# Loading the second pass's matrix in row pieces over all partitions

**Trace summary.** The page is one execution under the profiler, slowest core; times in us unless marked ns, Lnnn a source line. Parts: engine busy times, 40 slices in busy tenths (PEclk is TensorE's granted clock), DMA queues, the critical chain, the costliest instruction groups (busy, mean ns, idle before and its releaser), DMA issues.

```text
span 966.1 us, 16608 instructions
## 1 busy us (share of the span) xinstructions
PE 831.3 (86%) x6662; PEld 576.6 (60%) x6662; DVE 402.0 (42%) x357; ACT 213.3 (22%) x382; POOL 100.0 (10%) x182
## 2 busy tenths in 40 slices
PE   5889999999999999999999999987666757666665
PEld 4667677777777677767777677844344434343343
DVE  1232232322132323232322663687565565656554
ACT  1332322332233222333323244110000000000000
POOL 3120000000000000000000452021111111111112
PEclk9999999999999999999999998699988887888897
DMA  8999999898989999999995543999999999999991
GB/s 254 282 266 261 273 271 272 253 282 261 279 251 253 298 249 293 241 283 250 275 255 111 110 94 70 241 331 324 325 320 266 295 298 260 302 282 290 288 290 24
DMA packets 173943, 244.55 MB, mean 253 GB/s; under 512 B 20204, under 2 KB 81748, under 8 KB 173908
## 3 DMA queue, kind: packets, MB, share of 16 engines
q1 hardware_dynamic: 119152, 175.84, 66.5%
q10 hardware_dynamic: 54756, 68.22, 26.5%
HBM read 242.72 MB, written 1.31 MB: 253 GB/s over the span
## 4 chain that ended last, share of the span: by engine, by line
PE 61%; DMA 23%; SPq 9%; DVE 3%; issue 2%; ACT 1%; POOL 1%; ACTq 0%; POOLq 0%; DVEq 0%
DMA raw<-in_adj_dram 22%; PE ps L803 18%; PE ps L774 17%; PE ps L759 13%; SPq L238 6%; PE ps L935 3%; DVE tt L716 2%; PE ps L785 2%; PE ps L904 2%; SPq L332 1%; DMA rawq<-in_adj_dram 1%; PE ps L867 1%; PE ps L880 1%; SPq L318 1%; PE ps L872 1%
## 5 line engine op out<-in xcount | busy, mean ns | idle before, releaser
L935 PE MATMUL ps<-tt,Zm 128*64 128x256 f32 x1600 | 222.8, 438 | 109.2 <-DVE tt L716 108.3
L716 DVE STREAM_TRANSPOSE tt<-raw 128x2560 f32<-128x2560 f32 x80 | 222.6, 2823 | 132.9 <-DMA raw<-in_adj_dram 117.1
L935 PEld LDWEIGHTS ps<-tt,Zm 128*64 128x64 f32 x1600 | 135.0, 158 | 190.6 <-issue 101.7
L600 DVE TENSOR_TENSOR hT<-hT,ps 128x512 f32<-128x512 f32 x100 | 68.8, 688 | 337.4 <-PE ps L803 337.4
L392 ACT COPY AT<-ps 128x1024 f32<-128x1024 f32 x140 | 134.8, 1015 | 286.7 <-PE ps L803 286.3
L774 PE MATMUL ps<-raw,E 128*64 128x256 f32 x1600 | 190.8, 383 | 0.0
L774 PEld LDWEIGHTS ps<-raw,E 128*64 128x64 f32 x1600 | 114.1, 138 | 58.1 <-issue 2.6
L759 PE MATMUL ps<-ident,raw 128*128 128x128 f32 x1120 | 139.0, 278 | 0.0
L759 PEld LDWEIGHTS ps<-ident,raw 128*128 128x128 f32 x1120 | 122.3, 142 | 24.7 <-issue 24.2
L803 PE MATMUL ps<-AT,y 128*64 128x256 f32 x1120 | 136.3, 385 | 0.0
L803 PEld LDWEIGHTS ps<-AT,y 128*64 128x64 f32 x1120 | 74.3, 136 | 41.6 <-issue 10.5
(11 more groups left out here) (82 smaller groups left out, 370.4 us busy)
## 6 DMA issues: line engine op xcount, KB each, us to landing
raw<-in_adj_dram SPq DMA_DIRECT2D x100, 1024.0 KB, 9.3
raw<-in_adj_dram SPq DMA_DIRECT2D x80, 640.0 KB, 25.8
raw<-in_adj_dram ACTq DMA_DIRECT2D x80, 640.0 KB, 16.0
rawq<-in_adj_dram ACTq DMA_DIRECT2D x120, 128.0 KB, 6.1
rawq<-in_adj_dram SPq DMA_DIRECT2D x120, 128.0 KB, 7.6
out_dram<-X SPq DMA_DIRECT2D x20, 64.0 KB, 26.1
X<-in_x_dram SPq DMA_DIRECT2D x1, 512.0 KB, 9.7
X<-in_x_dram SPq DMA_DIRECT2D x1, 384.0 KB, 11.1
```

The lines of the kernel that those rows point to most:

```text
L600: dve.tensor_tensor(cols, cols, ps[:, BANK_P2 + g % 2, :], ALU.add).then_inc(h_added, 1)
L716: dve.transpose(tt[:, v % TBUF, :, :].rearrange("p j (b r) -> p j b r", r=BLK), blocks).then_inc(tt_made, 1)
L935: ins = pe.matmul(acc(m)[half:half + D, :], Zm[:, k, :], tt[:, v % TBUF, i, :], start=(k < 2), stop=(k >= SETS - 2))
```

**Starting point.**

| what | value |
|---|---|
| runs, us | 965.26, 968.53, 969.04 (median 968.53) |
| profiled execution, us | 967.94, span 966.1 |
| busy, share of the span | PE 86%, DVE 42%, ACT 22%, POOL 10% |
| L716, the second pass's transposes | 80, 222.6 us busy, 132.9 us idle before them, 117.1 of it for `raw` |
| L935, the second pass's products | 1600, 222.8 us busy, 109.2 us idle before them, 108.3 of it for `tt` |
| loads of the second pass | 80 by SyncE, 25.8 us to landing; 80 by ScalarE, 16.0 us to landing |
| DMA over the span | 244.55 MB, mean 253 GB/s |

**Computes.**

```python
# layer 1
u = par_u[0] * par_u[1] * (diag_u[:, None] * ego_u @ W_u) + ego_u      # first 2048 rows
i = par_i[0] * par_i[1] * (diag_i[:, None] * ego_i @ W_i) + ego_i      # other 3072 rows
e = concatenate([u, i])
h = adj @ (adj.T @ e)
out = (h - mean(h)) * rsqrt(var(h) + eps) * gamma + beta + x
x = layernorm(x + out)
# layer 2
hid = tanh(concatenate([x, t]) @ W1 + b1)
XB = x @ B.T
out = hid @ W2 + b2 + adj @ XB - sum(adj, axis=1) * XB
x = layernorm(x + out)
```

**Modification.** A piece is now 128 whole rows. Its columns are cut in 16 parts of 320; a part lies on 8 partitions, each of which holds 16 rows of it. One transfer loads the piece: even pieces by SyncE, odd ones by ScalarE. A set of 128 columns is one stretch of 32 columns from each of four parts. A step of VectorE transposes 1,024 elements per partition of one piece; its output is written with a stride of 16 elements, so that a set's rows lie in two runs of 128. There are five slots; the first one is also the room of `xS`, so that the piece for it waits for the products that make `Zm`. A slot comes free only with the last step of its group. `tt` has four buffers.

```diff
+PROWS = ROWS2 // PIECES
+PARTS = 16
+RI = P // PARTS
+RB = PROWS // RI
+PW = N // PARTS
+U = PARTS // Q
+NJ = PW // BLK
-SLOTS = 4
-TJ = 10
-TPP = SETS_P // TJ
-TBUF = 3
+SLOTS = 5
+TJ = 2
+TPG = NJ // TJ
+TBUF = 4
...
-            xS = sb("xS", [D, SETS, Q, BLK], scope=second)
-            raw2 = sb("raw2", [P, SLOTS, RB, QW], scope=second)
-            tt = sb("tt", [P, TBUF, TJ, ROWS2], scope=second)
+            raw2 = sb("raw2", [P, SLOTS, RB, PW], scope=second)
+            tt = sb("tt", [P, TBUF, TJ, PIECES, BLK, RB], scope=second)
...
+        xS = raw2[0:D, 0, :, :].rearrange("k b c -> k (b c)").rearrange("k (j u q c) -> k j u q c", u=U, q=Q, c=BLK)
+
+        def slot_of(n):
+
+            return (n + 1) % SLOTS
...
-        def quarter(n, q):
-
-            m, c = n // PIECES, n % PIECES
-            rows = adj[m * ROWS2:(m + 1) * ROWS2, (c * Q + q) * QW:(c * Q + q + 1) * QW]
-            return rows.rearrange("(b r) c -> r b c", r=BLK)
-
-        def load_quarter(eng, n, q, landed):
-            eng.dma_start(raw2[q * BLK:(q + 1) * BLK, n % SLOTS, :, :], quarter(n, q)).then_inc(landed, 16)
+        def load_piece(eng, n):
+
+            wait_slot(eng, n)
+            rows = adj[n * PROWS:(n + 1) * PROWS, :].rearrange("r (s c) -> s r c", s=PARTS)
+            eng.dma_start(raw2[:, slot_of(n), :, :], rows).then_inc(raw2_in[slot_of(n)], 16)
...
             if n >= SLOTS:
-                eng.wait_ge(tt_made, TPP * (n - SLOTS + 1))
+                m, c = divmod(n - SLOTS, PIECES)
+                eng.wait_ge(tt_made, PIECES * TPG * m + PIECES * (TPG - 1) + c + 1)
+            elif n == SLOTS - 1:
+                eng.wait_ge(zm_mm, SETS // ZB)
...
             for n in range(PIECES * NG2):
-                wait_slot(sp, n)
-                for q in (0, 1):
-                    load_quarter(sp, n, q, raw2_sp[n % SLOTS])
+                if n % PIECES == 0:
+                    load_piece(sp, n)
...
-            for n in range(SLOTS):
-                load_piece(n)
+            for n in range(1, SLOTS, PIECES):
+                load_piece(act, n)
...
             for m in range(2, NG2):
-                for c in range(PIECES):
-                    load_piece(m * PIECES + c)
+                load_piece(act, m * PIECES + 1)
                 finish(m - 2)
...
-            for n in range(PIECES * NG2):
-                slot = n % SLOTS
-                dve.wait_ge(raw2_sp[slot], 32 * (n // SLOTS + 1))
-                dve.wait_ge(raw2_act[slot], 32 * (n // SLOTS + 1))
-                if n == 0:
-                    dve.wait_ge(p2_done, 2 * NG * NB)
-                for h in range(TPP):
-                    v = n * TPP + h
+            dve.wait_ge(p2_done, 2 * NG * NB)
+            for m in range(NG2):
+                for h in range(TPG):
+                    v = m * TPG + h
                     if v >= TBUF:
                         dve.wait_ge(tt_read, 2 * (v - TBUF + 1))
-                    blocks = raw2[:, slot, :, h * TJ * BLK:(h + 1) * TJ * BLK].rearrange("p b (j c) -> p j b c", c=BLK)
-                    dve.transpose(tt[:, v % TBUF, :, :].rearrange("p j (b r) -> p j b r", r=BLK), blocks).then_inc(tt_made, 1)
+                    for c in range(PIECES):
+                        n = m * PIECES + c
+                        if h == 0:
+                            dve.wait_ge(raw2_in[slot_of(n)], 16 * (n // SLOTS + 1))
+                        blocks = raw2[:, slot_of(n), :, h * TJ * BLK:(h + 1) * TJ * BLK].rearrange("p b (j c) -> p j b c", c=BLK)
+                        dve.transpose(tt[:, v % TBUF, :, c, :, :].rearrange("p j r b -> p j b r"), blocks).then_inc(tt_made, 1)
...
-                for t in range(PIECES * TPP):
-                    v = m * PIECES * TPP + t
-                    pe.wait_ge(tt_made, v + 1)
-                    for i in range(TJ):
-                        k = t * TJ + i
+                for t in range(TPG):
+                    v = m * TPG + t
+                    pe.wait_ge(tt_made, PIECES * (v + 1))
+                    for i in range(TJ * U):
+                        k = t * TJ * U + i
+                        j, u = divmod(i, U)
                         half = k % 2 * D
-                        ins = pe.matmul(acc(m)[half:half + D, :], Zm[:, k, :], tt[:, v % TBUF, i, :],
+                        ins = pe.matmul(acc(m)[half:half + D, :].rearrange("d (h f) -> d h f", h=PIECES), Zm[:, k, :],
+                                        tt[:, v % TBUF, j, :, u * RI:(u + 1) * RI, :].rearrange("p h i b -> p h (i b)"),
                                         start=(k < 2), stop=(k >= SETS - 2))
```

More of the change, by code:

```diff
@@ L71 @@
 ROWS2 = 256
-RB = ROWS2 // BLK
 NG2 = N // ROWS2
 PIECES = 2
-QW = N // PIECES // Q
-SETS = N // P
-SETS_P = SETS // PIECES
-SLOTS = 4
-TJ = 10
-TPP = SETS_P // TJ
-TBUF = 3
+PROWS = ROWS2 // PIECES
[5 more added lines that the diff above has]
+NJ = PW // BLK
+SETS = N // P
+SLOTS = 5
+TJ = 2
+TPG = NJ // TJ
+TBUF = 4
 ZB = 8
@@ L214, in build @@
         zm_mm, zm_copied = sem("zm_mm"), sem("zm_copied")
-        raw2_sp = [sem(f"raw2_sp{c}") for c in range(SLOTS)]
-        raw2_act = [sem(f"raw2_act{c}") for c in range(SLOTS)]
+        raw2_in = [sem(f"raw2_in{c}") for c in range(SLOTS)]
         tt_made, tt_read = sem("tt_made"), sem("tt_read")
@@ L269, in set_runs @@
             while b < G * Q:
[L270 to L273, removed]
+                part, j = divmod(g * G * Q + b, NJ)
+                end = min(G * Q, b + NJ - j)
+                runs.append((b, end, j, part))
                 b = end
@@ L414, in _ @@
                     act.copy(xT[:, g * G * P:(g + 1) * G * P], ps[0:D, BANK_X1T, :]).then_inc(xT_copied, 1)
-                    for b0, b1, set0, q in set_runs(g):
-                        act.copy(xS[:, set0:set0 + b1 - b0, q, :],
+                    for b0, b1, j0, part in set_runs(g):
+                        act.copy(xS[:, j0:j0 + b1 - b0, part % U, part // U, :],
                                  ps[0:D, BANK_X1T, b0 * BLK:b1 * BLK].rearrange("k (j c) -> k j c", c=BLK)).then_inc(xS_copied, 1)
@@ L457, in finish @@
             def finish(m):
-                act.wait_ge(tt_read, 2 * PIECES * TPP * (m + 1))
+                act.wait_ge(tt_read, 2 * TPG * (m + 1))
                 if m >= 2:
@@ L903, in make_zm @@
                 for i in range(ZB):
+                    j, u = divmod(b * ZB + i, U)
                     ins = pe.matmul(ps[:, BANK_ZM + b % 2, i * D:(i + 1) * D],
-                                    xS[:, b * ZB + i, :, :].rearrange("k q c -> k (q c)"), BTc[:, :], start=True, stop=True)
+                                    xS[:, j, u, :, :].rearrange("k q c -> k (q c)"), BTc[:, :], start=True, stop=True)
                 ins.then_inc(zm_mm, 1)
@@ L928, in _ @@
                     pe.wait_ge(acc_copied, m - 1)
-                for t in range(PIECES * TPP):
-                    v = m * PIECES * TPP + t
-                    pe.wait_ge(tt_made, v + 1)
-                    for i in range(TJ):
-                        k = t * TJ + i
+                for t in range(TPG):
[4 more added lines that the diff above has]
+                        j, u = divmod(i, U)
                         half = k % 2 * D
-                        ins = pe.matmul(acc(m)[half:half + D, :], Zm[:, k, :], tt[:, v % TBUF, i, :],
+                        ins = pe.matmul(acc(m)[half:half + D, :].rearrange("d (h f) -> d h f", h=PIECES), Zm[:, k, :],
+                                        tt[:, v % TBUF, j, :, u * RI:(u + 1) * RI, :].rearrange("p h i b -> p h (i b)"),
                                         start=(k < 2), stop=(k >= SETS - 2))
-                        if i >= TJ - 2:
+                        if i >= TJ * U - 2:
                             ins.then_inc(tt_read, 1)
```

**Effect.** The edit cost 9.1% of the run time.

The changed kernel takes 1,054.5 us (median of four runs, 1,051.5 to 1,063.0) against 968.5 us before: 1.091 times as long by the means, 95% interval 1.083 to 1.100. Runs more than 1.5% above the fastest of the same kernel count as slow and stay out of every ratio given here (one of 985.5 us for the kernel before). The profiled execution has a span of 1,049.6 us.

A forecast was written before the change was run, and what follows sets the result against it. It took the second pass's loading as the bound: 94.4 MB from near 615.8 us take 297 us, to 913, plus a 22 us end, with the span 2.4 under the timed median: 937 us, 8 times in 10 between 900 and 1,020.

The forecast's parts named there:

- that the new transfers hold about 318 GB/s: Second pass's loading: one transfer over 128 partitions, engines reading one row side by side, holds a little under the early rate.
- the 297 that I put in: Second pass: 36 pieces of 2.62 MB, 94.4 MB, load in 297 us, from near 615.8 us to 913.
- the span that I added up (935): Whole kernel: loading ends at 913 us, then 22 us of tail; the span is 2.4 under the timed median.
- The way to a slower time that I named: Second pass: short packets written in step to few partitions hold loading to 268 GB/s, 352 us, 993 us in all.
- Transposes at 1.22 us each, hidden behind the loading: Second pass on VectorE: 200 transposes at 1.224 us, 12.2 us per group of 256 rows, under its 16.5 us of loading.
- 22 in my sum: End of second pass: 22 us after the last loading, including 12.2 us of transposing once both pieces have landed.
- allowed for twice as long and given it 0.1: Second slower way: transpose output 64 bytes apart doubles 1.224 us; 200 take 490 us, end near 1,120 us; chance 0.1.
- the start of the loading that counts: Second pass: the fifth piece waits for the last product that makes Zm, near 615.8 us; pieces 0 to 3 are early.
- loading as the bound: Second pass: transfers set the pace, with the DMA engines full from 622 us on in the kernel before.

**Why the prediction was wrong.**

I forecast 937 us and faster (968.5 before); it is 1,054.5 and slower.

**The step that failed: that the new transfers hold about 318 GB/s.** I took the rate of the old kernel's good stretches (321 to 344 GB/s) and argued that one transfer over 128 partitions, with the engines reading a row side by side, would keep it. Measured are 234 to 247 GB/s in windows of 20 and 40 us. From 613.4 us, where the fifth piece is issued, the 94.4 MB, with the rest of the fourth piece, last until about 1,020 us: 407 us instead of the 297 that I put in, which is 110 of the 115 us between the span that I added up (935) and the measured one (1,049.6).

**The cause is which partitions are written at the same time.** A piece is one transfer over all 128 partitions, but it doesn't write them all at once: each of the sixteen parts fills its eight partitions one after the other. So a transfer stands first in the lower four of every eight partitions and then in the upper four. With the piece cut in eight transfers, the lower four partitions of every eight on one queue and the upper four on the other, the kernel took 974.9 us instead of 1,054.5. With the very same eight transfers dealt out so that both queues write lower partitions together and then upper ones, it took 1,074.4.

The trace doesn't name the partition that an engine writes, but counting a queue's packets back from its last one, 2,048 to a piece, tells in which half of its transfer it stands. I took the microseconds from 630 to 1,000 us of the changed kernel in which both queues moved at least 40% of the bytes, no output was stored and neither queue was within a twentieth of a transfer of a change of half. Where both queues were in the same half, the rate was 191 to 232 GB/s (median 204, 89 us); where they were in opposite halves, 251 to 365 (median 355, 50 us). The order inside a transfer is inferred from these rates; they leave little room for another. A queue that is open alone stands in one half at a time, and its transfers get 210 GB/s with all 16 engines full. That a single queue can't do more is ruled out: in the first pass, SyncE's queue alone loads all 128 partitions, in another order, at 387 GB/s.

What no run separates is the partitions from the rows: the first half of a transfer is also the first 64 rows of its piece, in a kernel with packets of 2,560 bytes too (206 GB/s in the same half, 320 in opposite ones). The kernel before speaks for the partitions: its two queues load the same rows, each its own columns, one into partitions 0 to 63 and the other into 64 to 127, and brought 346 GB/s together and 206 where SyncE's queue was alone.

The Trainium skill, "SBUF — State Buffer", Door 1: The DMA port swizzle, says that DMA reaches SBUF over 16 ports, and that bits 2 to 4 and 6 of the partition's number choose the port. By that, four of every eight partitions (0 to 3, 8 to 11, ...) are on eight ports only, and so are partitions 0 to 63. Its asymptote for eight ports is about 218 GB/s; the 202 to 210 of this case's traces agree. The Trainium skill says on the same page, in "Can I just issue two DMAs to hit both halves?" that two transfers, one to each half of the partitions, brought only 6% more than one, and that one transfer over all 128 partitions is the only way to reach all ports. Here the measurement decides the other way on both: the old kernel's two queues, one to each half, brought 346 GB/s together and 206 when one was alone. Nor is it enough that a transfer spans all partitions: with one queue open the new kernel's brought 210 GB/s, the first pass's 387.

**The two levels were to be read in the trace of the kernel before.** I saw the old rate sink from 344 to 283 GB/s and took 318 as if the new transfers would cure it, without asking why it sank. In 32 of the 300 us from 640 to 940 us one queue moved at least 95% of the bytes, in 30 of them SyncE's, which writes partitions 0 to 63; there the old kernel stood at 206 GB/s. The old quarters on two queues were a way to keep two halves of the partitions open, and the change gave that up. But that is only part of the sinking: in 136 of the 300 us both queues were at work while output was stored in packets of 256 bytes, and there the loads came at 279 GB/s, against 329 in the other 132. Whether the storing itself takes that rate away was not tested.

**The way to a slower time that I named had the right place and two wrong points.** I said that short packets, written in step to few partitions, would hold the rate to 268 GB/s, 993 us. The few partitions were right and the size was too small: 202 GB/s while it lasts. The short packets were not it: with 2,560-byte packets on the same walk over the partitions the rate was 241 to 256 GB/s and the times 1,038.6 and 1,057.0 us, and with 1,280-byte packets and both halves open the rate reached 343 to 349.

**Transposes at 1.22 us each, hidden behind the loading: mis-sized, and with little effect on the time.** They took 1.885 us by the page, and a group's ten 17.5 us where I had put 12.2. The stride of 64 bytes in the output is the reason: without it they took 1.208 us. But in the changed kernel loading hid that, since VectorE still waited 94.1 us for data; without the stride the kernel took 1,046.6 us against 1,054.5 by the medians, with runs from 1,025 to 1,067. What it does cost is the end: from the last data at about 1,020 us to the end of the span 29.6 us passed, against 22 in my sum. Once both halves of the partitions were kept open by the eight transfers, the transposes became the bound (VectorE busy 40.00 of 40 us), and taking the stride away then moved 974.9 to 945.5 us. The Trainium skill, "SBUF — State Buffer", Door 1: The DMA port swizzle, says that accesses which leave a 16-byte line each time pay; the trace agrees, with 1.56 times as long by the page's means (1.885 over 1.208), where I had allowed for twice as long and given it 0.1.

**What held:** the start of the loading that counts (615.8 us forecast, 613.4 measured) and loading as the bound. With both faults taken out, by the eight transfers and by transposes without the stride, loading ran at 343 to 349 GB/s from 640 to 720 us and the kernel took 945.5 us, 9 us above my 937; 14 us of that kernel are a later start of the products (628.2 instead of 614.2 us), since ScalarE was busy issuing sixteen transfers.

**What to carry to other kernels.**

A transfer that names all partitions may still write only half of them at a time: look at which partitions its sixteen shares fill at the same moment, and arrange the queues that are open together so that they fill different ones. When the DMA engines are full and the rate has two levels (here 202 to 210 and 346 to 358 GB/s), compare short stretches of either level by which queue is open, and where in its transfer each queue stands, before taking the mean for a limit. And a faster engine behind a full DMA wins little: 121.5 us less of VectorE's busy time gave back 8 us by the medians (23 by that kernel's two shorter runs) until the loading was mended.

**What the runs showed of the hardware that was not expected.**

- Transfers of 2.62 MB over 128 partitions, one queue alone and all engines full, moved at 210 GB/s, hardly faster than transfers to partitions 0 to 63 (206); two queues reach 346 to 358. The first pass's loads over 128 partitions reached 387 with one queue alone.
- A packet's time about doubles with the partitions that are written at the same time: in the changed kernel a packet of 1,280 bytes took 112 ns (median) where both queues were in the same half of their transfers and 62 ns where they were in opposite halves; with packets of 2,560 bytes it was 205 and 129 ns.
- A transpose of 128x1,024 elements in float32 takes 1.21 us with its output side by side and 1.88 us by the page's mean with 64 bytes between elements.
- Sixteen transfers of 320 KB kept ScalarE's sequencer for 15.8 us, while the copies behind them waited.
